# Summing the squares of a gated norm: two halves added on POOL, half the column sums on PE, and one indirect store fewer in each step

## The chip, the cores and the metric

The kernel runs on one core of a Trainium2 chip. The metric is device time in microseconds (us) of one launch; all weights and inputs are in HBM at its start. Before the change, three timed runs gave 1145.23, 1147.33 and 1150.87 us, median 1147.33. The profiled execution took 1150.65 us, its span 1148.9 us.

## The reference

One layer of a network over 16 sequences of 256 rows with 256 columns (4096 rows):

1. A Mamba-2 block: layer norm, projection to a gate z (512), to x, B and C (512, 128, 128) and to dt (8 heads); a causal convolution with 4 taps; the chunked state-space product, which gives y (512 columns); then the gated norm and the output projection, a layer norm and the residual. The change lies in the gated norm:

```python
yg = y * jax.nn.silu(z)
var = jnp.mean(yg * yg, axis=-1, keepdims=True)
y = yg * jax.lax.rsqrt(var + EPS) * norm_w
return jnp.einsum('ble,de->bld', y, out_proj_w)
```

2. A mixture of experts: a router picks 6 of 64 experts for each row (capacity 768 rows an expert), each expert is a SwiGLU of width 176, a shared SwiGLU of width 352 is added, and then comes a layer norm with a residual.

## The kernel before

Five engine programs are written out by hand and tied together by semaphores: `need(engine, name, b)` waits until the stage called `name` has been done for batch `b`, and each stage counts up its own semaphore.

**Phase A** (the Mamba block, the router, and the sending of rows to their experts) is a software pipeline over steps n = 0 to 20. One batch is one sequence of 256 rows, and in step n each engine works on several batches: batch n in its first stage, n-1 in projections, convolution and decay factors, n-2 in the product with the decays and the gating, n-3 in the output projection and its norms, n-4 in the router's logits, n-5 in the choice of experts. Every engine has a fixed order of work in a step (`mamba(n)` of each block). TensorE (PE), VectorE (DVE), ScalarE (ACT) and GpSimd (POOL) all take part.

The squares go like this. DVE writes y plus the skip term into `yg` (L1360), POOL multiplies `yg` by the gate, 512 columns at a time, twice (L579 for the upper half, L582 for the lower one), and ACT squares all 1024 columns into `sq` (L1214), all for batch n-2. In the next step PE sums the squares over the 512 channels. Channels lie on partitions, in four blocks of 128, so the sum is a matrix product with `sq` as the stationary operand and one column of ones moving (L818): four blocks for each of two groups of 128 rows, eight products a batch, accumulated in one column of `bank[5]` for each group. DVE reads that into `msE` (L1446) and forms `b_ve`, POOL makes `b_rst` of it (L573) and DVE adds the normed rows to x (L1473).

POOL also sends rows to experts. A batch has twelve indirect stores of 128 rows each, one for each of 2 row groups and 6 choices (`scatter`, L553), from `hx` to `x_rows` in HBM, at row numbers in `slot_i`. They are numbered q = 0 to 191 over all batches and are spread over the steps by

```python
steady, drain = min(n, NB - 1) - LATE, max(0, n - NB + 1)
return max(0, min(PACE * steady + 12 * drain, 12 * NB))
```

(`sent`, L538): the number sent by the end of step n, with LATE = 6 and PACE = 12. Within a step there are five places: two scatters at each of places 0 to 3, and what is left at place 4. POOL's order in a step is: place 0; `a_nb` of batch n (L493), which ACT needs for the normed rows `xn`; place 1; `b_rst` and `c_all` of batch n-3 (L573, L575); the two gate products of batch n-2 (L579, L582); places 2 and 3; `h_nb` of batch n-3 (L589), which needs ACT's `h_rst` (L1224); place 4; and the product of decays with `Gm` in the upper half of `M0` for batch n-1 (L596). What `sent(20)` leaves over follows step 20 (L601).

Two of the scatters wait for the zero fill of `x_rows`, which SP's queue writes from the start of the kernel on (L382): q = 0 for the near part of every expert's rows, and q = 24 for the far part (`st_far`, L549).

DVE's order around it: the decays of batch n-2 into `M1` times `Gm` (L1424; 1024 columns, both inputs in SBUF, after ACT's `a_exp5`, L1082), two taps groups (L1352) with the lower half of `M0` times `Gm` between (L1433), the norm's moments and `msE`, a third taps group, then `yg` of batch n-2 (L1360), the row update (L1473), moments for the router, the choice of experts, and the next step's first taps group.

From step 17 on PE also does the shared SwiGLU for batches 0 to 9, in free places of the last steps and after them.

**The end of phase A.** Every engine runs `phase_a_over` (L347), which waits until all 192 scatters have landed. SP then loads the first experts' rows (`xg`, L404), and PE transposes them.

**Phase B** runs the 64 experts in a pipeline (transposes, gate and up, down, and POOL's indirect adds into `y_rows`), and a last part adds the pieces up, norms and stores.

Of the kernel before, what the change touches and what calls it, by code (L numbers as in the profile page):

```python
# [25 lines left out]
ALU = mybir.AluOpType  # L26
# [3 lines left out]
P = 128  # L30
# [7 lines left out]
XT = DI // P  # L38
# [20 lines left out]
EO = 4  # L59
HRING = 7  # L60
LATE = 6
PACE = 12
NONE = -3.0e38
GONE = -3.2e38
DRAINED = 6
# [16 lines left out]
                a_BC=1, a_zs0=1, a_zs1=1, a_x=1),  # L82
    vector=dict(a_conv0=6, a_conv1=6, a_conv2=6, a_dtx=1, a_dt3=2, a_bias=2, a_parts=3, a_MA=1, a_MC=1, a_yd0=2,
                a_yd1=2, a_o1=4, a_o2=2, a_x1=2, a_hm=6, a_nm=6, a_lg=1, a_top=6, a_plA=4, a_plB=9),
    gpsimd=dict(a_nb=1, a_br=2, a_hb=1, a_yg0=1, a_yg1=1, a_MB=1),
)
PER = dict(
    tensor=dict(e_T_ps=KD, e_G_ps=3, e_tail=1, e_D_ps=2, s_U_ps=3, s_D_ps=1),
# [2 lines left out]
    gpsimd=dict(y_sum=1, y_rs=3),  # L91
# [6 lines left out]
def build(nc, T):  # L98
    ctx = ExitStack()
    with ctx:  # L100
# [3 lines left out]
        def sem(name):  # L104
            return ctx.enter_context(nc.semaphore(name))
# [4 lines left out]
        S = {name: sem(name) for name in ROUND}  # L110
# [22 lines left out]
        ones = sb("ones", [P, P])  # L133
# [15 lines left out]
        def sa(name, shape, dt=FP32):  # L149
            return sb(name, shape, dt, pa)  # L150
# [21 lines left out]
        a_nm, a_nb, h_nm, h_nb, a_ln, h_ln = (sa(n, [P, TPB]) for n in "a_nm a_nb h_nm h_nb a_ln h_ln".split())  # L172
# [15 lines left out]
        yg, sq = sa("yg", [P, XT, SEQ]), sa("sq", [P, XT, SEQ])  # L188
# [46 lines left out]
        bank = [ctx.enter_context(nc.psum_tensor(f"bank{i}", [P, 512], FP32)) for i in range(8)]  # L235
# [29 lines left out]
        def need(eng, name, i, n=None):  # L265

            if isinstance(i, int):
                if i < 0:
                    return
            k = ROUND[name]  # L270
            if name.startswith("a_"):
                eng.wait_ge(S[name], min(i, NB - 1) * k + (k if n is None else n))
                return
            wait(eng, S[name], i * k + ((k if n is None else n) + CREDIT * k))
# [35 lines left out]
        def batch(n, lag):  # L310

            return n - lag if 0 <= n - lag < NB else None
# [175 lines left out]
        def _(pool):  # L488
# [49 lines left out]
            def sent(n):  # L538

                steady, drain = min(n, NB - 1) - LATE, max(0, n - NB + 1)  # L540
                return max(0, min(PACE * steady + 12 * drain, 12 * NB))

# [15 lines left out]
            def scatter_slots(n, place):  # L558

                first, end = sent(n - 1) + 2 * place, sent(n)  # L560
                for q in range(first, end if place == 4 else min(end, first + 2)):
                    scatter(q)

            def mamba(n):
                scatter_slots(n, 0)
                b = batch(n, 0)
                if b:
                    first_factors(b)
                scatter_slots(n, 1)
                b = batch(n, 3)  # L570
                if b is not None:
                    need(pool, "a_o2", b)
                    pool.tensor_tensor(b_rst[:], b_ve[:], neghalf[:], ALU.pow).then_inc(S["a_br"], 1)  # L573
                    need(pool, "a_br", b, 1)
                    pool.tensor_tensor(c_all[:, bass.ts(b, TPB)], b_mv[:, :, 0], b_rst[:], ALU.mult).then_inc(S["a_br"], 1)  # L575
                b = batch(n, 2)
                if b is not None:
                    need(pool, "a_yd1", b)
                    pool.tensor_tensor(yg[:, 2:4, :].rearrange("p k l -> p (k l)"), yg[:, 2:4, :].rearrange("p k l -> p (k l)"),  # L579
                                       zs[b % 2][:, 2:4, :].rearrange("p k l -> p (k l)"), ALU.mult).then_inc(S["a_yg1"], 1)  # L580
                    need(pool, "a_yd0", b)
                    pool.tensor_tensor(yg[:, 0:2, :].rearrange("p k l -> p (k l)"), yg[:, 0:2, :].rearrange("p k l -> p (k l)"),  # L582
                                       zs[b % 2][:, 0:2, :].rearrange("p k l -> p (k l)"), ALU.mult).then_inc(S["a_yg0"], 1)
                scatter_slots(n, 2)
                scatter_slots(n, 3)
                b = batch(n, 3)
                if b is not None:
                    need(pool, "a_hr", b)
                    pool.tensor_tensor(h_nb[:], h_nm[:], h_rst[:], ALU.mult).then_inc(S["a_hb"], 1)  # L589
                scatter_slots(n, 4)  # L590
                b = batch(n, 1)
                if b is not None:
                    need(pool, "a_Gm", b)
                    need(pool, "a_exp3", b)
                    need(pool, "a_exp2", b)
                    pool.tensor_tensor(M0[:, NH // 2:, :], M0[:, NH // 2:, :], Gm[:, None, 0:SEQ].to_broadcast([P, NH // 2, SEQ]),  # L596
                                       ALU.mult).then_inc(S["a_MB"], 1)
# [79 lines left out]
        def _(pe):  # L677
            start(pe, "tensor")

            def mm(out, lhsT, rhs, first=True, last=True):  # L680
                return nc.tensor.matmul(out, lhsT, rhs, start=first, stop=last)  # L681
# [99 lines left out]
            def mamba(n):  # L781
                b = batch(n, 1)
# [7 lines left out]
                b = batch(n, 2)  # L790
# [3 lines left out]
                b = batch(n, 3)  # L794
                if b is not None:
# [7 lines left out]
                    for k in range(XT):  # L803
                        last = mm(bank[1][:, bass.ts(0, DM)], yg[:, k, bass.ts(0, P)], wo[:, k, :], k == 0, k == XT - 1)
                    last.then_inc(S["a_out0_ps"], 1)
                    for k in range(XT):
                        last = mm(bank[1][:, bass.ts(1, DM)], yg[:, k, bass.ts(1, P)], wo[:, k, :], k == 0, k == XT - 1)
                    last.then_inc(S["a_out1_ps"], 1)
                side(n, 0)
                b = batch(n, 3)  # L810
                if b is not None:
                    if b == 15:
                        need(pe, "a_lg", b - 2)
                    need(pe, "a_sq", b)
                    need(pe, "a_exp0", b + 1)
                    for t in range(TPB):
                        for k in range(XT):
                            last = mm(bank[5][:, t:t + 1], sq[:, k, bass.ts(t, P)], ones[:, 0:1], k == 0, k == XT - 1)  # L818
                    last.then_inc(S["a_ms_ps"], 1)
                b = batch(n, 5)  # L820
                if b is not None:
# [11 lines left out]
                b = batch(n, 1)  # L833
# [3 lines left out]
                b = batch(n, 2)  # L837
# [11 lines left out]
                b = batch(n, 0)  # L849
# [5 lines left out]
                b = batch(n, 4)  # L855
# [4 lines left out]
                b = batch(n, 1)  # L860
                if b is not None:
# [12 lines left out]
                    for k in range(XT):  # L874
                        last = rotate(bank[0][:, bass.ts(k, P)], xbc[b % 2][:, k, bass.ts(0, P)])
# [10 lines left out]
                b = batch(n, 4)  # L886
                if b is not None:
# [5 lines left out]
                    for t in range(TPB):  # L893
                        for dd in range(KD):
                            last = mm(bank[5][:, bass.ts(t, NE)], hT_all[:, dd, b * SEQ + t * P:b * SEQ + t * P + P],
                                      wg[:, dd, :], dd == 0, dd == KD - 1)
                    last.then_inc(S["a_lg_ps"], 1)
                b = batch(n, 1)
                if b is not None:
                    need(pe, "a_yd0", b - 1)  # L900
                    for k in range(XT):
                        last = rotate(bank[4][:, bass.ts(k, P)], xbc[b % 2][:, k, bass.ts(1, P)])
                    last.then_inc(S["a_xs1_ps"], 1)
                b = batch(n, 0)
                if b is not None:
                    need(pe, "a_xT", b)
                    for t in range(TPB):
                        for dd in range(KD):
                            last = mm(bank[2][:, bass.ts(t, NH)], xT[:, dd, bass.ts(t, P)], win[:, dd, DI + CD:DIN],
                                      dd == 0, dd == KD - 1)  # L910
                    last.then_inc(S["a_dt_ps"], 1)
                b = batch(n, 1)
# [4 lines left out]
                b = batch(n, 0)  # L917
                if b is not None:
                    project(0, bank[7]).then_inc(S["a_xbc0_ps"], 1)
                b = batch(n, 1)  # L920
# [768 lines left out]
```

## Time and profile before

| what | value |
|---|---|
| timed runs, median (lowest to highest) | 1147.33 us (1145.23 to 1150.87) |
| profiled execution | 1150.65 us, span 1148.9 us |
| phase A, to the last scatter's end on POOL | 515.1 us |
| phase B and the last part | from there to the end |
| busy over the span: PE, DVE, ACT, POOL | 93%, 55%, 49%, 62% |
| granted TensorE clock, mean | 0.967 |

The profile is one execution, with times from the span's start. Busy shares over the whole span mix the two phases, so the stretches are read one by one. In a timeline row the first number is the start, the second the length, then engine, line, operation and tiles, how often, and in brackets how long the engine sat idle before and what ended that ("issue" is time in which it waited for nothing that the profile shows). Several equal instructions in a row are merged into one, with their count.

### The profile page before, as it was taken

To read this page: it belongs to the slowest core of one execution; us is meant where nothing else is said; L and a number is where in the kernel's file an instruction comes from. 1 tells how busy PE (TensorE), PEld (TensorE's weight loads), DVE (VectorE), ACT (ScalarE), POOL (GpSimd) and SP (SyncE) were. 2 spreads that over 40 slices of the span, in tenths; PEclk is the share of its full clock that TensorE was granted. 3 is DMA by queue.
4 is the path that set the end of the run, shared out by engine and by line. 5 is a ranking of instruction groups with operands and counts; after the bars stand their busy time and mean duration, and the time that the engine had idled before them with its cause. 6 is when DMAs were issued, how large, how long until landed. Compare 5 with 4: busy or idle time off the path is not lost.

```text
span 1148.9 us, 22794 instructions
## 1 busy us (share of the span) xinstructions
PE 1067.2 (93%) x5889; PEld 818.9 (71%) x5890; DVE 633.5 (55%) x1846; ACT 566.5 (49%) x1263; POOL 712.7 (62%) x634
## 2 busy tenths in 40 slices
PE   6999999499999999898999999999999999999981
PEld 5788888388888877785666666666666667666761
DVE  4788999499999973313333443332333343433297
ACT  5987888288888855322323333332332233332143
POOL 3223268278888787770736876764583875765586
PEclk9999999799999998998999999999999999999895
DMA  9999999993222223334969998996897998997655
GB/s 328 396 383 385 355 303 297 303 305 117 87 76 84 79 87 119 129 127 133 216 132 196 221 217 205 209 229 134 190 178 178 202 235 187 204 219 119 129 170 178
DMA packets 145765, 230.90 MB, mean 201 GB/s; under 512 B 16032, under 2 KB 114464, under 8 KB 145568
## 3 DMA queue, kind: packets, MB, share of 16 engines
q1 hardware_dynamic: 103872, 168.88, 46.3%
q0 software_dynamic: 41824, 61.21, 27.5%
q8 instruction: 30, 0.49, 0.2%
q14 instruction: 39, 0.32, 0.1%
HBM read 91.58 MB, written 138.44 MB: 200 GB/s over the span
## 4 chain that ended last, share of the span: by engine, by line
PE 68%; SPq 16%; DVE 4%; issue 4%; POOL 3%; DMA 2%; ACT 2%; DVEq 0%; POOLq 0%; ACTq 0%
PE bank L681 47%; SPq L382 16%; PE bank L977 8%; PE bank L684 6%; PE bank L982 6%; DMA x_rows<-we_all 1%; POOL x_rows L553 1%; PE bank L698 1%; DVE c_st L1328 1%; POOL c_rs L667 0%; PE bank L703 0%; DVE cacc L1625 0%; DVE fin L1634 0%; DVE acc L1352 0%; DMA yb<-y_rows 0%
## 5 line engine op out<-in xcount | busy, mean ns | idle before, releaser
L624 POOL DMA_INDIRECT y_rows<-eo,rowid x220 | 341.0, 1550 | 207.2 <-issue 94.8
L681 PE MATMUL bank<-xgT,we_all 128*128 128x384 f32 (+1 forms) x1104 | 299.5, 426 | 4.0 <-DVE xgT L1567 3.1
L553 POOL DMA_INDIRECT x_rows<-hx,slot_i x192 | 199.9, 1041 | 74.7 <-issue 53.9
L681 PEld LDWEIGHTS bank<-xgT,we_all 128*128 128x128 f32 x1104 | 176.6, 188 | 94.4 <-issue 8.4
L681 PE MATMUL bank<-xT,win 128*128 128x256 f32 x640 | 152.9, 387 | 0.1
L1576 DVE TENSOR_TENSOR hid<-sg,bank 128x512 f32<-128x512 f32 x64 | 44.0, 688 | 176.7 <-PE bank L681 176.7
L681 PEld LDWEIGHTS bank<-xT,win 128*128 128x128 f32 x640 | 119.0, 194 | 15.4 <-issue 0.8
L1279 ACT ACTIVATE eo<-bank,wrow 128x256 f32<-128x256 f32 x128 | 53.8, 471 | 135.6 <-PE bank L982 114.3
L1352 DVE SCALAR_TENSOR_TENSOR acc<-bank,convp,acc 128x253 f32<-128x253 f32 (+2 forms) x288 | 116.1, 471 | 3.8 <-ACT acc L1111 3.8
L977 PE MATMUL bank<-we_all,hid 128*128 128x256 f32 x440 | 106.3, 381 | 2.0 <-DVE eo L1597 2.0
L977 PEld LDWEIGHTS bank<-we_all,hid 128*128 128x128 f32 x440 | 83.9, 191 | 28.1 <-issue 2.4
L1272 ACT ACTIVATE sg<-bank 48x512 f32<-48x512 f32 x64 | 37.8, 591 | 127.3 <-PE bank L681 127.3
L681 PE MATMUL bank<-hT_all,wsu 128*128 128x256 f32 (+1 forms) x384 | 87.1, 385 | 2.0 <-issue 2.0
L1270 ACT ACTIVATE sg<-bank 128x512 f32<-128x512 f32 x64 | 38.2, 597 | 94.4 <-PE bank L681 94.4
L681 PEld LDWEIGHTS bank<-hT_all,wsu 128*128 128x128 f32 (+1 forms) x384 | 70.5, 184 | 16.3 <-ACT eo L1279 2.6
L982 PE MATMUL bank<-we,hid 64*128 64x256 f32 x440 | 73.2, 411 | 0.0
L1567 DVE COPY xgT<-bank 128x512 f32<-128x512 f32 x64 | 44.3, 692 | 41.8 <-issue 18.6
L684 PE MATMUL bank<-ident,xg 128*128 128x128 f32 x440 | 63.6, 285 | 3.2 <-issue 2.1
L684 PEld LDWEIGHTS bank<-ident,xg 128*128 128x128 f32 x440 | 48.3, 144 | 24.7 <-issue 24.5
L1597 DVE TENSOR_SCALAR eo<-bank,wrow 128x256 f32<-128x256 f32 x64 | 30.7, 480 | 62.7 <-issue 51.0
L681 PE MATMUL bank<-wsd,s_hd 128*128 128x256 f32 (+1 forms) x192 | 50.1, 415 | 13.7 <-DVE s_hd L1373 13.7
L982 PEld LDWEIGHTS bank<-we,hid 64*128 64x128 f32 x440 | 44.1, 188 | 24.8 <-issue 21.6
(203 smaller groups left out, 1770.5 us busy)
## 6 DMA issues: line engine op xcount, KB each, us to landing
x_rows<-we_all SPq DMA_DIRECT2D x64, 642.0 KB, 19.3
xg<-x_rows SPq DMA_DIRECT2D x64, 481.5 KB
we_all<-in_we SPq DMA_DIRECT2D x64, 368.0 KB
x_rows<-we_all SPq DMA_DIRECT2D x64, 321.0 KB
y_rows<-we_all SPq DMA_DIRECT2D x2, 4864.0 KB, 36.4
we_all<-in_we SPq DMA_DIRECT2D x64, 128.0 KB
yb<-y_rows SPq DMA_DIRECT2D x32, 256.0 KB, 3.3
we<-in_we SPq DMA_DIRECT2D x128, 48.0 KB
```

Source lines behind the costliest of these rows:

```text
L382: sp.dma_start(x_rows[first:first + (j1 - j0) * P].rearrange("(p j) c -> p j c", p=P), blank[:, j0:j1]).then_inc(done, 16)
L553: pool.indirect_dma_start(x_rows, bass.IndirectOffsetOnAxis(ap=slot_i[f % HRING][:, k:k + 1], axis=0), hx[f % HRING][:, k // TOPK, :], Non ...
L624: pool.indirect_dma_start(y_rows[par], bass.IndirectOffsetOnAxis(ap=idx[:, j:j + 1], axis=0), src[:, j, :], None, bounds_check=YROWS - 1, ...
L681: return nc.tensor.matmul(out, lhsT, rhs, start=first, stop=last)
L684: return nc.tensor.transpose(out, in_, ident[:])
L977: return nc.tensor.matmul(bank[5 + j // 2][:, bass.ts(j % 2, DM)], hd[:, 0, bass.ts(j, P)], we[par][:, KD * GW:], start=j % 2 == 0, stop=F ...
L982: return nc.tensor.matmul(bank[5 + j // 2][:, bass.ts(j % 2, DM)], hd[at, 1, bass.ts(j, P)], we1[par][at, :], start=False, stop=True, skip ...
L1270: f(sg[par][:, 0, :], bank[2][:], ACT.Silu).then_inc(S["e_silu"], 1)
L1279: f(eo[d[2] % EO][:, j, :], bank[5][:, bass.ts(j, DM)], ACT.Copy, scale=wrow[d[2]][:, j:j + 1]).then_inc(S["e_eoa"], 1)
L1352: v.scalar_tensor_tensor(out=acc[:, k, s:], in0=src[:, k % 2 * SEQ:(k % 2 + 1) * SEQ - s], scalar=convp[:, k, KW - 1 - s:KW - s], in1=acc[ ...
L1567: v.tensor_copy(xgT[t[2] % 2][:, 1, :], bank[1][:]).then_inc(S["e_xTv"], 1)
L1576: v.tensor_tensor(hid[par][:, 0, :], sg[par][:, 0, :], bank[3][:], ALU.mult).then_inc(S["e_hid"], 1)
```

## The change

Three things. POOL gets one addition a batch, at the end of a step between place 4 of the scatters and the product into `M0`: it waits for ACT's squares of batch n-2 and adds the upper two blocks of `sq` to the lower two, in place, 512 columns. PE then waits for that addition (`a_sqs`) in place of the squares (`a_sq`), and sums two blocks in place of four: four products a batch in place of eight. And PACE is 11, so steps 7 to 15 send eleven scatters each and not twelve; place 4 has three of them and not four, and nine are left over for the steps after 15 and the end. The steps after 15 send twelve each, as before.

```diff
-PACE = 12
+PACE = 11
...
-    gpsimd=dict(a_nb=1, a_br=2, a_hb=1, a_yg0=1, a_yg1=1, a_MB=1),
+    gpsimd=dict(a_sqs=1, a_nb=1, a_br=2, a_hb=1, a_yg0=1, a_yg1=1, a_MB=1),
...
                 scatter_slots(n, 4)
+                b = batch(n, 2)
+                if b is not None:
+                    need(pool, "a_sq", b)
+                    pool.tensor_tensor(sq[:, 0:2, :].rearrange("p k l -> p (k l)"), sq[:, 0:2, :].rearrange("p k l -> p (k l)"),
+                                       sq[:, 2:4, :].rearrange("p k l -> p (k l)"), ALU.add).then_inc(S["a_sqs"], 1)
...
-                    need(pe, "a_sq", b)
+                    need(pe, "a_sqs", b)
                     need(pe, "a_exp0", b + 1)
                     for t in range(TPB):
-                        for k in range(XT):
-                            last = mm(bank[5][:, t:t + 1], sq[:, k, bass.ts(t, P)], ones[:, 0:1], k == 0, k == XT - 1)
+                        for k in range(2):
+                            last = mm(bank[5][:, t:t + 1], sq[:, k, bass.ts(t, P)], ones[:, 0:1], k == 0, k == 1)
                     last.then_inc(S["a_ms_ps"], 1)
```

## Rows read from the trace of the kernel before

**Rows 1.** Part 1 of the page: busy time of each engine.
```profile
PE 1067.2 (93%) x5889; PEld 818.9 (71%) x5890; DVE 633.5 (55%) x1846; ACT 566.5 (49%) x1263; POOL 712.7 (62%) x634
```
**Rows 2.** Busy time by stretch: one step, after the stall, start of phase B.
```profile
core 0: us, PE busy (x) PEld busy (x) DVE busy (x) ACT busy (x) POOL busy (x), PEclk, DMA share, GB/s
...
321.26:345.74 24.48, 24.48 (x178) 21.33 (x178) 23.44 (x75) 21.31 (x53) 19.99 (x19) 1.00 0.23 83
...
222.00:243.00 21.00, 16.29 (x99) 14.19 (x100) 12.83 (x49) 16.27 (x36) 15.93 (x19) 0.79 0.90 297
...
523.50:533.00 9.50, 8.39 (x26) 5.48 (x27) 1.68 (x6) 1.79 (x3) 0.00 (x0) 0.64 0.42 123
```
**Rows 3.** Timeline of POOL in one steady step, from one product into M0 to the next.
```profile
315.63 2.38 POOL L596 TENSOR_TENSOR M<-M,Gm 128x1024 f32<-128x1024 f32 x1
318.17 1.80 POOL L553 DMA_INDIRECT x_rows<-hx,slot_i  x1 [0.17 <-issue]
...
325.86 0.20 POOL L575 TENSOR_TENSOR c_all<-b_mv,b_rst 128x2 f32<-128x2 f32 x1
327.19 1.28 POOL L579 TENSOR_TENSOR yg<-yg,zs 128x512 f32<-128x512 f32 x1 [1.13 <-DVE yg L1360]
328.42 1.27 POOL L582 TENSOR_TENSOR yg<-yg,zs 128x512 f32<-128x512 f32 x1
...
335.25 0.99 POOL L553 DMA_INDIRECT x_rows<-hx,slot_i  x1 [0.29 <-issue]
...
340.10 2.37 POOL L596 TENSOR_TENSOR M<-M,Gm 128x1024 f32<-128x1024 f32 x1
```
**Rows 4.** Timeline of DVE in the same step.
```profile
315.44 3.66 DVE L1424 TENSOR_TENSOR M<-M,Gm 128x1024 f32<-128x1024 f32 x1 [0.30 <-ACT M L1082]
...
321.36 1.21 DVE L1433 TENSOR_TENSOR M<-M,Gm 128x1024 f32<-128x1024 f32 x1
...
326.25 0.86 DVE L1360 SCALAR_TENSOR_TENSOR yg<-xbc,dsk,bank 128x256 f32<-128x256 f32 x2
```
**Rows 5.** Waits of SP's queue, 440 to 530 us: us in total, times, longest.
```profile
SPq L351 <- DMA x_rows<-hx,slot_i: 79.2, 2, 61.2
```
**Rows 6.** Timeline of POOL and then PE at the end of phase A.
```profile
514.11 0.97 POOL L553 DMA_INDIRECT x_rows<-hx,slot_i  x1 [0.31 <-issue]
...
518.52 2.86 PE L681 MATMUL bank<-wsd,s_hd 128*128 128x256 f32 x12 [1.10 <-DVE s_hd L1373]
523.48 0.88 PE L684 MATMUL bank<-ident,xg 128*128 128x128 f32 x6 [2.09 <-issue]
```
**Rows 7.** Groups of POOL, 221.5 to 515.2 us: busy, mean ns | idle before.
```profile
L553 POOL DMA_INDIRECT x_rows<-hx,slot_i x168 | 173.6, 1033 | 68.1 <-issue 47.3 <-DMA x_rows<-we_all 20.3 <-ACT M L1076 0.3
...
L579 POOL TENSOR_TENSOR yg<-yg,zs 128x512 f32<-128x512 f32 x9 | 11.5, 1273 | 8.5 <-DVE yg L1360 8.5
```
**Rows 8.** Timeline around the fill's end: POOL, then ACT in both steps.
```profile
221.62 1.01 POOL L553 DMA_INDIRECT x_rows<-hx,slot_i  x1 [20.26 <-DMA x_rows<-we_all]
...
223.92 0.21 POOL L493 TENSOR_TENSOR a_nb<-a_nm,a_rs 128x2 f32<-128x2 f32 x1
...
236.72 0.19 POOL L589 TENSOR_TENSOR h_nb<-h_nm,h_rst 128x2 f32<-128x2 f32 x1 [1.64 <-ACT h_rst L1224]
237.44 0.99 POOL L553 DMA_INDIRECT x_rows<-hx,slot_i  x1 [0.53 <-issue]
...
224.16 1.09 ACT L1176 ACTIVATE xn<-x_all,a_nb,a_rs 128x256 f32<-128x256 f32 x2 [19.44 <-POOL a_nb L493]
...
331.44 1.06 ACT L1214 ACTIVATE sq<-yg 128x1024 f32<-128x1024 f32 x1
```
**Rows 9.** Timeline of PE in the same step: the column sums and what follows.
```profile
319.94 1.84 PE L681 MATMUL bank<-ones,sq 128*128 128x1 f32 x16
321.64 0.27 PE L681 MATMUL bank<-chosen,tri_strict 128*128 128x256 bf16 x1
```
**Rows 10.** Group of POOL's additions of 512 columns in the last part: busy, mean ns.
```profile
L660 POOL TENSOR_TENSOR rest<-yb 128x512 f32<-128x512 f32 x16 | 20.6, 1286 | 10.1 <-DMA yb<-y_rows 9.9
```

## The prediction

> **What bounds the kernel now.** I read the busy table first, then stretches, then one step engine by engine, and last the place where phase A hands over to phase B. PE is busy 93% of the span [rows 1], and in a steady step of phase A for all 24.48 us of it, at the full granted clock; DVE is busy 23.44 us there, ACT 21.31, POOL 19.99 [rows 2]. So PE seems to be the bound, and a cheaper sum on PE a gain.
>
> Two further views say otherwise. POOL's busy time leaves out the 0.30 us before each scatter: from one product into `M0` to the next (315.63 to 340.10, 24.47 us) the one real hole is 1.13 us, before the first gate product, waiting for DVE's `yg` [rows 3]. And that wait belongs to a ring. DVE's product into `M1` (start 315.44) takes 3.66 us where the same shape takes 1.21 later; it ends at 319.10, 1.09 after POOL's product into `M0` (315.63 + 2.38 = 318.01) [rows 3, 4]. The two do not run side by side: DVE's waits for POOL's. From there DVE works without a hole to the end of `yg` at 327.11, POOL's gate product starts at 327.19, and 12.91 us later POOL starts the next product into `M0`. The ring is 2.38 + 1.09 + 8.01 + 0.08 + 12.91 = 24.47 us, as long as PE's step. What little slack it has is the 0.29 us after `h_nb`, against 0.17 where no wait came before [rows 3].
>
> The second view is the end of phase A. SP waits for the scatters' landing, 61.2 us in one wait [rows 5]. POOL sends scatters up to 515.08, each 0.97 us and 0.31 before it, 1.28; PE ends its shared work at 521.4 and starts on the experts at 523.48, when the rows are loaded [rows 6]. So phase B starts when POOL has sent its 192nd scatter. Between the release of q = 24 at 221.62 and 515.08 POOL sends 168 of them, and its holes that are waits for another engine are small: 8.5 us before the gate product [rows 7], 1.64 once at `h_nb` [rows 8]. **For the end of phase A POOL is the bound from 221.62 on**, and the release itself is set by the fill's DMA (POOL waits 20.26 us for it [rows 8]).
>
> **The change, part by part.** *PE's sums.* The sixteen records of eight products take from 319.94 to 321.64 [rows 9], 1.70 us, so four products save 0.85 a batch, 13.6 us over sixteen. Before 221.62 any saving only lengthens POOL's wait for the fill, so it is worth nothing. After it, the saving shortens a step only if the ring lets it: I take 0.
>
> *POOL's additions.* The same addition on the same shape stands in the last part, 1.29 us each [rows 10]; two gate products in a row start 1.23 us apart [rows 3]. With the product into `M0` right behind it I take 1.24; the ends differ by 0.5 us over nine. Seven of the sixteen (batches 0 to 6) come in steps 2 to 8, before the fill's end, and are hidden by that wait. Nine (batches 7 to 15, steps 9 to 17) come after: 9 x 1.24 = **+11.2 us**.
>
> *PACE.* It makes no scatter go away. Before the release 24 are sent either way, afterwards 168 either way; nine move from inside the steps to the end, so a step's POOL work stays equal (one scatter of 1.28 out, one add of 1.24 in) and the end gets longer. This is the same +11.2, seen from the other side. Rings hold: `hx` has seven buffers, and batch b's last scatter is still sent by step 16 for b = 8, three steps ahead of its reuse. DMA traffic is equal, and SP's queue gets nothing new.
>
> *The shifted stall.* `sent(8)` is 22 and not 24, so q = 24 is now the first of place 1 in step 9 and no longer of place 0: `a_nb` of batch 9 goes ahead of the stall. That takes 0.21 and a gap of 0.17 out of the time after it, and ACT, which today sits 19.44 us for `a_nb`, goes on meanwhile [rows 8]. `h_rst` then comes before POOL gets to `h_nb` (which is 2 scatters, `b_rst`, two gate products and 4 scatters after the release), so the 1.64 us wait and the longer restart after it (0.53 in place of 0.17) go: -0.38 - 1.64 - 0.36 = **-2.4**.
>
> *Gaps.* With PE ahead, ACT's `h_rst` is no longer just in time; the 0.29 after `h_nb` becomes 0.17 in steps 10 to 15: 6 x 0.12 = **-0.7**. The ring itself becomes 24.47 - 0.12 - 1.28 + 1.24 = 24.31 us; PE could do 24.48 - 0.85 = 23.63 and will wait.
>
> *The new waits.* POOL's add waits for ACT's squares; behind it stand the product into `M0` and, through it, DVE and PE. The squares end at 332.50 and POOL comes by at about 338.8: covered by 6 us of scatters [rows 3, 8]. If that cover went, up to 6 us a step would be the price. PE's sum waits for the add; it starts at 319.94, the add would end at about 315.6: 4.3 us of cover [rows 3, 9]. ACT's next squares still wait for PE's sum, which is no later.
>
> *The start of phase B.* PE now waits some 8 us more before the experts. It already starts on a lowered clock (0.64 from 523.5 to 533, so 3.4 us lost; after the 15 us hole 0.79 over 21 us, 4.4 us lost [rows 2]): 0 to +1, I take 0.
>
> Sum: +11.2 - 2.4 - 0.7 = +8.1. On the profiled execution 1150.65 + 8.1 = 1158.8; that one is 3.3 above the median, so for the median 1147.33 + 8.1 = **1155.4 us**. Bounds: if nothing is recovered, 11.2 plus 1 for the clock, 1159.5; if on top of the recovered 3.1 all 8.5 us of POOL's waits for `yg` close [rows 7], 8.1 - 8.5 = -0.4, 1146.9.
>
> **A rule against the row.** What decides whether those 8.5 us close is who goes first, DVE's `M1` or POOL's product, since they do not run side by side. The row: DVE's started 0.19 us earlier, at 315.44, and POOL's ran through in 2.38 all the same, right behind its scatter, while DVE's took three times its length [rows 3, 4]. The Trainium skill (SBUF — State Buffer, "Who interferes with whom") says that whoever issues first gets the shared pair for the whole instruction and the other blocks. The row does not bear that out for this pair, though the starts of the records need not be the moment of issue.
>
> **The rivals.**
> 1. *DVE slips in between the add and the product.* DVE's `M1` would come about 0.5 us before the product's start, during the add. If it goes next, it ends 1.09 after the add; POOL then needs 2.38 and the rest up to `c_all`, 326.06 - 315.63 = 10.43 less 0.81 of a scatter no longer stretched (1.80 against 0.99), 9.6 [rows 3], and 12.91 - 0.12 - 1.28 + 1.24 = 12.75 to the next add's end: 1.09 + 9.6 + 12.75 = 23.4, below PE's 23.63. Then PE sets the step, and six steps (10 to 15) save 0.85 each, 5.1 in place of 0.7: +3.7, 1151.0. For it: a boundary between two POOL instructions behind DVE's start, which today's order does not have. Against it: the gate products follow each other with no visible gap. By the rule of the Trainium skill this is what would happen: DVE waits for the add alone, and then holds off the product.
> 2. *All of POOL's waits close*: 1146.9, as above. It needs DVE ahead by 1.13 in each step, more than rival 1 gives.
> 3. *PE is the bound right through, and it gets faster*: all sixteen savings reach the end, 1147.33 - 13.6 = 1133.7. Its place is the hand-over: it decides once PE's shared work, and not the last scatter, ends phase A. For it, PE's 24.48 of 24.48; against it, the scatters running on to 515.08 with SP behind them.
> 4. *PE waits for the add*, in place of the squares: it needs POOL 4.3 us later against PE than today. One us a step, nine times, would make 1155.4 + 9 = 1164. For it: PE's own earlier pace; against it: POOL gets to the add earlier too.
>
> **How the numbers follow.** My forecast 0.65 (its own range 1153 to 1160), rival 1 0.20, rival 2 0.08, rival 3 0.04, rival 4 0.03. A measurement of this kernel tells some 0.5% from no change, 5.7 us: 1141.6 to 1153.1 is "same". Slower: 0.65 + 0.03 = 0.68; same: 0.20 + 0.08 = 0.28; faster: 0.04. The range 1149 to 1160 takes in rival 1 and the upper bound and leaves out rivals 2 to 4, 0.15.
>
> **What would show it.** Right: PE's sums as 8 records in 0.85 us; POOL's adds of about 1.25 us straight before the product into `M0`; steps from 250 to 390 us still about 24.3 us long, with new holes on PE there; `M1` still about 3.6 us or more; `a_nb` of batch 9 before the stall, which still ends near 221; the last scatter's end near 523 and the first expert transposes near 531. Wrong: steps of 23.6 us with `M1` at 1.2 (rival 1), a last scatter at or before 515 (rivals 2 and 3), PE waiting for POOL's add (rival 4).

## The result, and the profile after

The changed kernel takes 1156.05 us (median of 7 runs, 1153.73 to 1157.9) against 1147.33 (7 runs): ratio 1.0073, 95% interval 1.0056 to 1.009, so 0.73% slower. The prediction was 1155.4, range 1149 to 1160, with 0.68 on slower. The profiled execution took 1155.42 us, its span 1153.7. Lines below the edit moved: the new addition is L594, the product into `M0` L601, DVE's product into `M1` L1429, its `yg` L1365, PE's helper L686.

Part 1 of the page after:

```profile
PE 1059.5 (92%) x5745; PEld 810.2 (70%) x5762; DVE 637.6 (55%) x1846; ACT 566.4 (49%) x1263; POOL 733.0 (64%) x650
```

Against [rows 1] POOL is busy 20.3 us more (16 additions of 1.29 would be 20.6) and PE 7.7 less, where sixteen sums shorter by 0.89 (1.84 to 0.95) would make 14: part of what PE was spared shows up elsewhere as busy. PE's timeline at one batch's column sums:

```profile
198.54 0.95 PE L686 MATMUL bank<-ones,sq 128*128 128x1 f32 x8
199.35 0.27 PE L686 MATMUL bank<-chosen,tri_strict 128*128 128x256 bf16 x1
```

Eight records, 0.81 us to the next instruction, against sixteen and 1.70 in [rows 9]. Now POOL through one steady step (start, length, then as in [rows 3]):

```profile
282.45 1.29 POOL L594 TENSOR_TENSOR sq<-sq 128x512 f32<-128x512 f32 x1
283.69 2.37 POOL L601 TENSOR_TENSOR M<-M,Gm 128x1024 f32<-128x1024 f32 x1
286.22 1.81 POOL L553 DMA_INDIRECT x_rows<-hx,slot_i  x1 [0.17 <-issue]
...
293.59 0.20 POOL L575 TENSOR_TENSOR c_all<-b_mv,b_rst 128x2 f32<-128x2 f32 x1
295.24 1.28 POOL L579 TENSOR_TENSOR yg<-yg,zs 128x512 f32<-128x512 f32 x1 [1.45 <-DVE yg L1365]
...
306.76 1.29 POOL L594 TENSOR_TENSOR sq<-sq 128x512 f32<-128x512 f32 x1
308.00 2.37 POOL L601 TENSOR_TENSOR M<-M,Gm 128x1024 f32<-128x1024 f32 x1
```

and DVE at that step's end:

```profile
307.56 3.90 DVE L1429 TENSOR_TENSOR M<-M,Gm 128x1024 f32<-128x1024 f32 x1
311.38 2.42 DVE L1357 SCALAR_TENSOR_TENSOR acc<-bank,convp,acc 128x255 f32<-128x255 f32 x6
```

The step is 308.00 - 283.69 = 24.31 us long; the addition costs 1.24 start to start. `M1` starts at 307.56, while the addition runs, and still ends 1.09 after POOL's product (308.00 + 2.37 = 310.37, 311.46), as before. The ring of [rows 3, 4] is intact, one addition in, one scatter out. In the windows view (columns as in [rows 2]) the same step and the start of phase B read

```profile
283.69:308.00 24.31, 24.05 (x169) 20.43 (x169) 23.59 (x75) 21.27 (x53) 19.94 (x21) 1.00 0.21 75
...
526.70:537.00 10.30, 8.71 (x34) 6.17 (x34) 2.79 (x9) 2.94 (x5) 0.00 (x0) 0.73 0.52 140
```

PE still looks busy 24.05 of 24.31 us, with x169 in place of x178 and a step only 0.17 shorter: a busy figure near the step is no proof of a bound ("all three, old places" below shows the same instructions in 23.51).

POOL around the fill's end:

```profile
216.26 0.99 POOL L553 DMA_INDIRECT x_rows<-hx,slot_i  x1 [15.45 <-DMA x_rows<-we_all]
...
231.15 1.29 POOL L594 TENSOR_TENSOR sq<-sq 128x512 f32<-128x512 f32 x1
234.11 2.36 POOL L601 TENSOR_TENSOR M<-M,Gm 128x1024 f32<-128x1024 f32 x1 [1.67 <-ACT M L1081]
...
253.87 0.19 POOL L589 TENSOR_TENSOR h_nb<-h_nm,h_rst 128x2 f32<-128x2 f32 x1 [0.53 <-ACT h_rst L1229]
254.59 0.99 POOL L553 DMA_INDIRECT x_rows<-hx,slot_i  x1 [0.53 <-issue]
```

The release is the moment at which the fill has landed and POOL sends q = 24. `a_nb` is ahead of the stall, as predicted, and POOL then gets to the product 16.2 us after the release (before, 20.65): in that step nine scatters stand behind the release and not twelve, and the addition is new. But now ACT's `a_exp2` is late there (1.67), and one step on `h_rst` (0.53). POOL's groups from 216 to 521 us, to be read beside [rows 7]:

```profile
L553 POOL DMA_INDIRECT x_rows<-hx,slot_i x168 | 177.0, 1054 | 62.8 <-issue 46.5 <-DMA x_rows<-we_all 15.5 <-DVE r L1529 0.9
L601 POOL TENSOR_TENSOR M<-M,Gm 128x1024 f32<-128x1024 f32 x8 | 18.9, 2368 | 1.7 <-ACT M L1081 1.7
L594 POOL TENSOR_TENSOR sq<-sq 128x512 f32<-128x512 f32 x9 | 11.6, 1292 | 0.1
L579 POOL TENSOR_TENSOR yg<-yg,zs 128x512 f32<-128x512 f32 x9 | 11.5, 1274 | 9.8 <-DVE yg L1365 9.8
```

And the end of phase A, POOL and then PE:

```profile
519.97 0.97 POOL L553 DMA_INDIRECT x_rows<-hx,slot_i  x1 [0.30 <-issue]
...
512.82 2.86 PE L686 MATMUL bank<-wsd,s_hd 128*128 128x256 f32 x12 [1.11 <-DVE s_hd L1378]
526.77 1.54 PE L689 MATMUL bank<-ident,xg 128*128 128x128 f32 x6 [11.09 <-DMA xg<-x_rows]
```

**Where the time went.** "The experts start" means the start of PE's first transposes of expert rows. From the release to the last scatter's end POOL takes 520.94 - 216.26 = 304.7 us; before, 515.08 - 221.62 = 293.5 [rows 6, 8]: +11.2. The experts start 5.83 us after that end and PE has waited 11.09 for their rows. Before, they started 8.4 after POOL's end but only 2.10 after PE's last shared product (521.38 to 523.48, "issue" [rows 6]): there PE was the later of the two, and POOL had 8.4 - 5.83 = 2.6 us to spare. So from the release to the experts it is 310.5 against 301.9, +8.6; from there on 626.9 against 625.4, +1.5. This pair's release is 5.4 earlier, so the spans differ by 4.8; the profiled execution of before lay 3.3 above its median and that of after 0.6 below, which makes the 8.7 us of the medians. Single profiles of one kernel differ by a few us: against a second profile of the kernel before (below, "before again"), POOL's stretch is longer by 9.6 us (304.68 against 295.04) and the one up to the experts by 6.8.

### The profile page after: what moved, and what is told of

Its sections match the earlier page's. It is cut to its first block, busy times and chain, and to the rows that moved or that the text cites. A ratio compares the mean times of both kernels' runs of the same rounds, so it can differ in the third digit from the quotient of the medians.

```text
span 1153.7 us, 22538 instructions
## 1 busy us (share of the span) xinstructions
PE 1059.5 (92%) x5745; PEld 810.2 (70%) x5762; DVE 637.6 (55%) x1846; ACT 566.4 (49%) x1263; POOL 733.0 (64%) x650
## 4 chain that ended last, share of the span: by engine, by line
PE 47%; DVE 3%; issue 2%; POOL 2%; DMA 1%; ACT 1%; DVEq 0%; SPq 0%; ACTq 0%; POOLq 0%
PE bank L686 29%; PE bank L982 8%; PE bank L987 6%; PE bank L689 5%; POOL x_rows L553 1%; DVE c_st L1333 1%; DVE cacc L1630 0%; POOL c_rs L672 0%; DVE fin L1639 0%; DMA xg<-x_rows 0%; DMA yb<-y_rows 0%; ACT cn L1309 0%; DMA x_rows<-hx,slot_i 0%; DVE c_mv L1337 0%; DVE c_nm L1341 0%
## 5 line engine op out<-in xcount | busy, mean ns | idle before, releaser
L686 PE MATMUL bank<-xgT,we_all 128*128 128x384 f32 (+1 forms) x1104 | 299.9, 427 | 3.2 <-DVE xgT L1572 1.4
L553 POOL DMA_INDIRECT x_rows<-hx,slot_i x192 | 203.6, 1060 | 69.2 <-issue 52.8
L686 PEld LDWEIGHTS bank<-xgT,we_all 128*128 128x128 f32 x1104 | 178.0, 190 | 92.8 <-issue 6.2
L686 PE MATMUL bank<-xT,win 128*128 128x256 f32 x640 | 154.2, 389 | 0.0
L686 PEld LDWEIGHTS bank<-xT,win 128*128 128x128 f32 x640 | 119.7, 195 | 15.7 <-issue 0.7
L686 PE MATMUL bank<-hT_all,wsu 128*128 128x256 f32 (+1 forms) x384 | 87.1, 385 | 2.0 <-issue 2.0
L686 PEld LDWEIGHTS bank<-hT_all,wsu 128*128 128x128 f32 (+1 forms) x384 | 70.5, 184 | 16.1 <-ACT eo L1284 2.4
L686 PE MATMUL bank<-wsd,s_hd 128*128 128x256 f32 (+1 forms) x192 | 49.8, 413 | 15.6 <-DVE s_hd L1378 15.6
```

Source lines behind the costliest of these rows:

```text
L553: pool.indirect_dma_start(x_rows, bass.IndirectOffsetOnAxis(ap=slot_i[f % HRING][:, k:k + 1], axis=0), hx[f % HRING][:, k // TOPK, :], Non ...
```

## The experiments

The table sets each profile against its own release, since the release itself differs from run to run and chip to chip (some of the chips gave 1147 for the kernel before, others 1140). "Against before" compares with runs of the kernel before on the same chip: the difference of the medians, and the ratio of all runs with its 95% interval. The other columns are in us; those with a plus count from the release, and "step" is the time from one product into `M0` to the next. The expectations give some totals as plain times; these were set for a chip that gives 1147 for the kernel before, and are read as differences.

| kernel | against before, us (ratio, 95%) | release | last scatter's end | last shared product's end | experts start | step |
|---|---|---|---|---|---|---|
| before | | 221.6 | +293.5 | +299.8 | +301.9 | 24.46 |
| after | +8.7 (1.0056 to 1.009) | 216.3 | +304.7 | +299.4 | +310.5 | 24.31 |
| after again | +8.3 (1.0063 to 1.0088) | 217.0 | +304.4 | +299.4 | +310.3 | 24.30 |
| add, PACE 12 | +8.3 (1.0055 to 1.0081) | 219.8 | +302.7 | +308.9 | +311.0 | 25.56 |
| PACE 11 alone | +8.2 (1.0066 to 1.0092) | 218.0 | +305.0 | +299.1 | +310.7 | 24.45 |
| half the sum | -3.2 (0.9943 to 0.9978) | 219.7 | +294.0 | +299.5 | +301.6 | 24.35 |
| before again | +1.2 (0.9995 to 1.002) | 218.4 | +295.0 | +301.6 | +303.7 | 24.46 |
| add on DVE | -2.0 (0.9969 to 0.9989) | 210.3 | +293.3 | +300.2 | +302.3 | 24.43 |
| relief alone | +3.1 (1.0017 to 1.0039) | 210.5 | +293.7 | +303.8 | +305.9 | 24.45 |
| both | +0.8 (0.9993 to 1.0019) | 211.0 | +292.3 | +299.6 | +301.7 | 24.4 |
| all three | +6.6 (1.0034 to 1.0067) | 216.8 | +300.2 | +309.2 | +311.3 | 25.8 |
| add on POOL, relieved | +3.5 (1.002 to 1.0047) | 218.5 | +293.9 | +303.7 | +305.8 | 24.8 |
| all three, old places | -5.8 (0.9925 to 0.9957) | 210.7 | +287.2 | +295.1 | +297.2 | 23.56 |
| add on DVE, beside it | -2.1 (0.9962 to 0.9998) | 210.3 | +293.1 | +297.0 | +299.1 | 24.4 |

In every row the experts start at the later of two times: the last scatter's end + 5.7 to 6.0 us, or the last shared product's end + 2.1.

**After again**, unaltered:

> The changed kernel, unaltered, beside the others. Both theories: 1153 to 1158 us. It is there for a second profile. The fill of x_rows let POOL go at 221.6 us before and at 216.3 after the change, 5.4 earlier; I expect that time to move by some us between executions of one kernel (214 to 224 here), and POOL's time from the release to the last scatter's end to stay where it was, 304 to 306 us, against 293 to 294 of the kernel before.

Measured 1155.89 against 1147.61. The profile repeats the first one within 0.3 us from the release to the experts.

**The addition with PACE 12**, the changed kernel with one edit:

```diff
-PACE = 11
+PACE = 12
```

> The changed kernel with PACE back at 12: the add on POOL and the four products stay, the nine scatters go back into the steps. Theory P (POOL's serial work from the fill's release on sets when the experts start): the same work in another place, so steps of about 25.6 us (24.3 plus one scatter of 1.28), a shorter end, and a total within 3 us of the changed kernel, 1153 to 1159. Theory E (PE's step is the bound and its 0.85 us arrives; the loss is the nine scatters left to the end): without the tail the gain shows, below 1145.

Measured 1155.89: neither better nor worse than with PACE 11. The step is 25.56, one addition longer than 24.31. DVE's `M1` and PE at the end of phase A:

```profile
317.75 5.16 DVE L1429 TENSOR_TENSOR M<-M,Gm 128x1024 f32<-128x1024 f32 x1
```
```profile
525.82 2.86 PE L686 MATMUL bank<-wsd,s_hd 128*128 128x256 f32 x12 [1.11 <-DVE s_hd L1378]
```

`M1` is stretched to 5.16 by a POOL that comes a whole addition later, and PE's shared work ends at 528.68, so PE and no longer POOL starts phase B late. What follows: PACE 11 does not save the additions, it only chooses where they are paid, in the steps (then PE is late) or behind them (then POOL is).

**PACE 11 alone**, the kernel before with PACE 11 and no addition:

> The kernel before with PACE 11 and nothing else: no add, eight products. Theory P: PE's step of 24.46 us stays, POOL idles 1.28 us more in each, and nine scatters are sent later: the last scatter 8 to 11 us later than before, of which about 2.6 are hidden since PE was not ready for the experts that much earlier; 1152 to 1157. If the loss were the adds alone, with PACE worth nothing, 1146 to 1149. Theory E: the tail costs 9 x 1.28 = 11.5, 1156 to 1160.

Measured 1155.81, as slow as the whole change, although nothing is added. DVE's `M1`, then POOL's gate products by groups:

```profile
310.24 2.45 DVE L1424 TENSOR_TENSOR M<-M,Gm 128x1024 f32<-128x1024 f32 x1 [0.39 <-ACT M L1082]
```
```profile
L579 POOL TENSOR_TENSOR yg<-yg,zs 128x512 f32<-128x512 f32 x9 | 11.4, 1271 | 12.2 <-DVE yg L1360 12.2
```

The step stays at 24.45: DVE now waits for ACT and POOL for DVE (12.2 us, against 8.5 [rows 7] and 9.8 in the two profiles of before), while the nine scatters run behind the steps. The two parts of the change are therefore not costs that add up: each alone costs 8.2 to 8.3 us and both together 8.3 to 8.7.

**Half the sum**, the kernel before with four products in place of eight and no addition, so that the upper two blocks of squares are left out of the sum:

```diff
-                        for k in range(XT):
-                            last = mm(bank[5][:, t:t + 1], sq[:, k, bass.ts(t, P)], ones[:, 0:1], k == 0, k == XT - 1)
+                        for k in range(2):
+                            last = mm(bank[5][:, t:t + 1], sq[:, k, bass.ts(t, P)], ones[:, 0:1], k == 0, k == 1)
```

> The kernel before with four products in place of eight and no add: it leaves the upper two blocks of the squares out of the sum. PE's saving of 0.85 us a batch alone, with nothing put on POOL, PACE 12. Theory P: steps of 24.3 to 24.4 us, since POOL and DVE's ring does not get shorter, and a total of 1145.5 to 1147.5, 0 to 2 us less than before. Theory E: steps of 23.6 us and 0.85 x 9 = 7.7 us less after the release, 1138 to 1141.

Measured 1144.42, 3.2 us under before. The step is 24.35 and the experts start at +301.6, against +301.9 and +303.7 in the two profiles of before. The total missed the narrower forecast by about a microsecond; by the profile 0.3 to 2.1 us of it lie between the release and the experts, and the rest was not placed. Of PE's saving of 13.6 us by itself, some 3 arrive (2.5 to 6.5 by the interval).

**Before again**, unaltered, as a yardstick for single profiles:

> The kernel before, unaltered, for a second profile. From the fill's release to the last scatter's end 293 to 294 us, from the release to the first expert transposes 301.5 to 302.5, and PE's last shared product 2.1 us ahead of these (PE is the later of the two). The release itself may differ by 5 us and more from the first profile's 221.6; if it lies at 219 or above on a chip where kernels with PACE 11 lay at 216 to 218, the changed place of the waiting scatter gives 2 to 3 us back, otherwise it is spread.

Measured +1.2 us, no difference, yet its release came 3.2 us earlier and its experts started 1.8 later after the release than in the first profile, outside the range that was expected. POOL's waits for `yg` from the release to the last scatter are longer too, in the same kernel:

```profile
L579 POOL TENSOR_TENSOR yg<-yg,zs 128x512 f32<-128x512 f32 x9 | 11.4, 1271 | 9.8 <-DVE yg L1360 9.8
```

Differences of that size between two profiles prove nothing.

**The addition on DVE**: the kernel before, PACE 12, with PE's half sum and the addition at the end of DVE's step instead of POOL's.

```diff
+                b = batch(n, 2)
+                if b is not None:
+                    need(dve, "a_sq", b)
+                    v.tensor_tensor(sq[:, 0:2, :].rearrange("p k l -> p (k l)"), sq[:, 0:2, :].rearrange("p k l -> p (k l)"),
+                                    sq[:, 2:4, :].rearrange("p k l -> p (k l)"), ALU.add).then_inc(S["a_sqs"], 1)
```

> The addition of the two halves on DVE, at the end of its step, in place of POOL; four products, PACE 12. It computes all of the reference. Theory: the experts start at the later of POOL's last scatter + 5.8 us and PE's last shared product + 2.1 us; and DVE's M1 waits 2.4 us a step for POOL's M0 product anyway, so 0.6 us more on DVE costs nothing. POOL's ring stays: steps of 24.35 us as in e3_half_the_sum, POOL 293 to 295 us from the release to the last scatter, total 1143.5 to 1147. Rival: DVE was full (23.4 of 24.5 us busy), so each step gets 0.6 us longer: 1150 to 1153.

Measured 1138.30 against 1140.32. On DVE the addition takes 0.68 us, and off POOL the whole loss is gone. But the step is still 24.43: the ring through POOL stands as before, and so most of PE's saving stays unused. (The cut shows the addition alone; PE's side is as in the change.)

**Relief alone**: the kernel before, with the two small products `a_nb` and `h_nb` on ACT, and POOL's scatters in places of 3, 3, 2, 2 and 2 to fill the gap.

```diff
-                first, end = sent(n - 1) + 2 * place, sent(n)
-                for q in range(first, end if place == 4 else min(end, first + 2)):
+                at = (0, 3, 6, 8, 10, 12)
+                first, end = sent(n - 1) + at[place], sent(n)
+                for q in range(first, end if place == 4 else min(end, sent(n - 1) + at[place + 1])):
...
+                    need(act, "a_nr", b)
+                    for t in range(TPB):
+                        f(a_nb[:, t:t + 1], a_nm[:, t:t + 1], ACT.Copy, scale=a_rs[:, t:t + 1]).then_inc(S["a_nb"], 1)
```

(and the same for `h_nb`; both are taken out of POOL's order)

> The kernel before with POOL relieved and nothing taken from PE: the two small products a_nb and h_nb go to ACT, and each step sends 3, 3, 2, 2, 2 scatters at its five places in place of 2, 2, 2, 2, 4, so that one leaves the ring. Eight products, PACE 12. Theory: POOL gets 4 to 8 us ahead, but PE's step is still 24.46 us and PE was the later of the two at the start of the experts (by 2.6 us): 1145 to 1148, no more than 2 us gained. If POOL alone were the bound, as I had it in the prediction: 1139 to 1143.

Measured 3.1 us slower, a miss. POOL's groups show why nothing was won in the steps:

```profile
L584 POOL TENSOR_TENSOR M<-M,Gm 128x1024 f32<-128x1024 f32 x8 | 18.8, 2353 | 15.4 <-ACT M L1064 15.3
```

POOL is no longer behind; it waits 15.3 us for ACT's `a_exp2`. The loss is PE's: its shared work ends at +303.8 against +299.8 and +301.6 in the two profiles of before, though the steady step is 24.45. It arises right behind the release, where six scatters in place of four now stand ahead of `b_rst` when the stall ends: the first product into `M0` starts at +22.5, after 3.89 us of waiting for `a_exp2` (before, +20.7 and +21.7), and the step behind it takes 25.5. That the six scatters are the cause is argued from this trace and was not tested by itself.

**Both**, the addition on DVE with that relief:

> Both together: the addition on DVE with four products on PE, and POOL relieved as in e6_relief_alone. Theory (ring and PE are co-bounds, neither pays alone): steps of 23.6 us, set by PE, 0.75 us less a step and some 6 to 8 us less up to the experts: 1138 to 1142, less than the sum of the two alone would say. Rival: DVE becomes the bound, with M1 waiting 2.4 us and the add: steps of 24.3 to 24.5, 1144 to 1147.

Measured 1141.12 against 1140.32, no difference. Step 24.4, DVE with no idle time ahead of `M1`, PE waiting 0.57 us a step for DVE's `dtx`. The rival, DVE as the next bound, held.

**All three**: both, with the new places only from step 10 on, and ACT taking `a_exp5` (for DVE's `M1`) ahead of `a_exp2` (for POOL's product).

```diff
-                    need(act, "a_dec_ps", b, 4)
-                    first_decays(2, bank[6], "a_exp2")
...
+                    need(act, "a_dec_ps", b, 4)
+                    first_decays(2, bank[6], "a_exp2")
```

> e7_both with two things mended that its trace showed: the places 3, 3, 2, 2, 2 hold from step 10 on only (in step 9 they put six scatters ahead of b_rst after the stall), and ACT makes the decays that DVE's M1 needs (a_exp5) ahead of those that POOL's product needs (a_exp2), so that M1 comes first and runs in 1.2 us in place of 2.4. Theory (each engine of the ring and PE have to get shorter together): steps of 23.6 us set by PE, the experts 5 to 8 us earlier after the release than before (294 to 297), a total 4 to 8 us under the kernel before. Rival: DVE or ACT is the next bound at 24.3 us, within 2 us of e5_add_on_dve.

Measured 6.6 us slower, a plain miss. A step takes 25.8 us. POOL and DVE in one:

```profile
314.10 3.48 POOL L584 TENSOR_TENSOR M<-M,Gm 128x1024 f32<-128x1024 f32 x1 [2.77 <-ACT M L1064]
```
```profile
301.31 0.88 DVE L1467 SCALAR_TENSOR_TENSOR x_all<-bank,b_rst,x_all 128x256 f32<-128x256 f32 x2 [2.10 <-POOL c_all L567]
314.13 1.22 DVE L1418 TENSOR_TENSOR M<-M,Gm 128x1024 f32<-128x1024 f32 x1
```

`M1` is down to 1.22, but POOL now starts its product late and stretched, has six scatters to send before `b_rst` and `c_all`, and DVE waits 2.10 us for them: a new ring through the same two engines.

**The addition on POOL, relieved**: the changed kernel with PACE 12, the two small products on ACT, the new places from step 10 on, and ACT's exchange.

> The change's own addition on POOL and four products, PACE 12, with the relief of e9_all_three (a_nb and h_nb on ACT, places, ACT's order). Theory: the nine additions cost POOL 11.2 us after the release; the relief takes off 0.9 a step and the holes before the gate products close, so POOL is full at 23.6 to 23.9 us a step and ends about where it did before: the total is 0 to 5 us under the kernel before, and 2 to 5 above e9_all_three. If the addition itself were the harm, whatever POOL has else to do: 5 to 9 us above the kernel before.

Measured 3.5 us slower, a miss: 0 to 5 under was forecast. POOL itself did what was hoped: its scatters end at +293.9, as before, with nine additions more in the time. But steps go between 24.2 and 25.2 (24.8 in the mean), and PE ends its shared work at +303.7. From 240 to 390 us PE waits 5.4 us in all, over five steps, for DVE's taps (`acc`), so DVE is the late one; its `M1` takes 1.73 to 2.33 there, against 1.22 in "all three".

**All three, old places**: "all three" with one line undone.

```diff
-                at = (0, 3, 6, 8, 10, 12) if n >= 10 else (0, 2, 4, 6, 8, 12)
+                at = (0, 2, 4, 6, 8, 12)
```

> DVE adds the halves, ACT does the products into a_nb and h_nb and takes a_exp5 before a_exp2, all twelve scatters a step at the old places (2, 2, 2, 2 and 4). Theory (the ring through b_rst and c_all made e9 slow, because six scatters stood ahead of b_rst in place of four): DVE no longer waits 2.1 us a step for POOL's c_all, steps of 23.6 to 24.2 us, the experts' first transposes 296 to 300 us after the release, total 2 to 6 us under the kernel before. Rival (with ACT's swap POOL's product waits some 2.8 us a step for a_exp2 whatever the places are): steps of 24.4 us or more, the experts 301 us or more after the release, total from 2 us under to 4 us over.

Measured 1133.70 against 1139.46, 0.59% faster; the theory's three numbers came in (the step, 23.56, just below its range; the experts at +297.2; the total at -5.8). One step in the windows view, and POOL and DVE at its end:

```profile
283.81:307.38 23.57, 23.51 (x169) 20.45 (x169) 21.74 (x76) 22.01 (x57) 18.23 (x18) 1.00 0.23 85
```
```profile
304.11 2.86 POOL L584 TENSOR_TENSOR M<-M,Gm 128x1024 f32<-128x1024 f32 x1 [1.27 <-ACT M L1064]
```
```profile
303.52 1.22 DVE L1418 TENSOR_TENSOR M<-M,Gm 128x1024 f32<-128x1024 f32 x1
304.88 2.43 DVE L1346 SCALAR_TENSOR_TENSOR acc<-bank,convp,acc 128x255 f32<-128x255 f32 x6
```

DVE's wait for `c_all` is gone with the two scatters. DVE goes first, POOL's product waits in its place, where POOL has slack, and no engine but PE fills the step: 23.51 us for 169 instructions. Here PE's shorter sum reaches the step, 24.46 - 23.56 = 0.90.

**The addition on DVE, beside it**, on the same chip:

> The version with DVE's add alone, unaltered, on the same chip as the run beside it: both theories say 2 to 3 us under the kernel before, as in its first run (ratio 0.9979), steps of 24.43 us and the experts about 302 us after the release.

Measured 1137.39, -2.1 us, close to the -2.0 of its first run; its interval (0.9962 to 0.9998) does not meet that of "all three, old places" (0.9925 to 0.9957), though only by a little. Its experts start at +299.1 and not near +302: in this profile PE's shared work ends 3.2 us earlier than in the first one of the same kernel. "All three, old places" is the best version found: 5.8 us under the kernel before on its chip, where the changed kernel, on other chips, lay 8.3 to 8.7 above it.

## Why the prediction was right, point by point

- *POOL, not PE, ends phase A; PE's saving is worth 0.* Held for the changed kernel: there POOL alone starts phase B, with PE waiting 11.09 us. It did not hold for the kernel before, where PE was the later one (the missing term below). "Half the sum" gives the saving's worth without POOL's load: 3.2 us of the 13.6. That it is worth 0 under that load is argued from PE's 11.09 us of waiting; no run had the addition on POOL together with the full sum.
- *Nine additions, +11.2.* Held: nine of them, 1.24 start to start.
- *PACE is the same cost seen from the other side.* Held, shown by "add, PACE 12" and "PACE 11 alone": each by itself costs the same as both.
- *The ring stays, 24.31 us.* Held (24.29 to 24.41 in the five steady steps). Its stretch rose, `M1` from 3.66 to 3.90.
- **The step that failed: the shifted stall and the gaps, -3.1 us recovered.** What was named did come: `a_nb` went ahead of the stall, the wait at `h_nb` in the step of the stall is gone, and the gap behind `h_nb` in the steady steps is 0.17. But I did not ask what was late next, and new waits took most or all of it back. POOL reaches the first product 4.5 us sooner after the release, and ACT's `a_exp2` is not ready (1.67 of waiting); in the next step `h_rst` is late (0.53, and 0.53 in place of 0.17 behind it). Waits for `yg` are 9.8 us, against 8.5 and 9.8 in the two profiles of before, so they did not close, and that they rose is not shown. On POOL the net of the additions, the recoveries and the new waits is +11.2 against the first profile of before and +9.6 against the second, not +8.1: of the 3.1, between 0 and 1.6 came through.
- **The term that was missing, -2.6 us.** I had the experts wait for the last scatter alone. In [rows 6] they start 2.09 us after PE's own last product with "issue" and no DMA as the releaser: PE was the later one, and 2.6 us of POOL's lateness cost nothing. In the second profile of before the slack is of the same size (8.65 - 5.83 = 2.8). By luck it nearly cancelled the failed step, so the total was better than its working.
- *Phase B, taken at 0 of 0 to 1.* It is 1.5 us longer in this pair (626.9 against 625.4; 626.4 in "after again", 624.6 to 625.9 in the other profiles). 0.66 of that stands in the first transposes, 1.54 against 0.88, and there the granted clock is the reason (after, then before, columns as in [rows 2]):

```profile
526.77:528.31 1.54, 1.53 (x6) 1.14 (x6) 0.00 (x0) 0.59 (x1) 0.00 (x0) 0.50 0.45 138
523.48:524.36 0.88, 0.87 (x6) 0.63 (x6) 0.00 (x0) 0.30 (x1) 0.00 (x0) 0.96 0.00 0
```

After 11.09 us without work PE starts at 0.50, its level of 1.2 GHz; before, after 2.09 us, at 0.96, nearly all at 2.4. But the kernel before falls to 0.50 a moment later and stays there longer: over the first 10.3 us its mean is 0.67, and after the change 0.73. The second set of transposes ends 9.89 us after the start now (535.62 + 1.04) and 10.59 before (533.03 + 1.04), so the lost 0.66 is made up by then. The 1.5 us arise later and were not traced; "PACE 11 alone", with the same 1.54, takes 625.4.
- *The release unchanged.* Open. With PACE 11 on the slower chips it came at 216.3, 217.0 and 218.0; with PACE 12 at 216.8 to 221.6 in six profiles. They overlap, though on the one chip that ran both it came at 217.0 and 218.0 against 219.7 and 219.8. +8.6 and +1.5 make +10.1 from the release on, the medians +8.7.
- *Rival 1, DVE slips in between addition and product.* Fell: `M1` started during the addition, 0.44 us before the product, and POOL's product ran in 2.37 all the same. The rule of the Trainium skill (SBUF — State Buffer, "Who interferes with whom"), that issue order decides which of the two blocks, does not describe this row if the starts of the records are the order of issue. In "all three, old places" POOL's product comes out of a wait for ACT, DVE's started 0.59 earlier, and there the row agrees with it: DVE takes 1.22 and POOL's 2.37 becomes 2.86.
- *Rival 2, all of POOL's waits close:* fell, those for `yg` are still 9.8 us. *Rival 3, PE bound right through:* fell here; PE fills the step once POOL's ring is taken out of the way, and that version is 5.8 us faster than the kernel before and 3.7 faster than the addition on DVE, not 13.6. *Rival 4, PE waits for the addition:* not in the steady steps, but once behind them, and again in "after again":

```profile
407.24 1.05 PE L686 MATMUL bank<-ones,sq 128*128 128x1 f32 x8 [2.10 <-POOL sq L594]
```

It cost nothing at the end, since PE later waited 11.09 us for the rows.

What stays open: which of the three edits of the best version could be left out (ACT's exchange was not tried without the two small products on ACT), and whether the addition on POOL would do with the old places too.

## What to carry to other kernels

Before moving work off the busiest engine, follow one step round from engine to engine and add up the ring: an engine busy for 24.48 of 24.48 us did not hold this step alone, and work moved from it onto the ring was paid in full. Where two engines meet at a hand-over, read what ended each one's wait and price the later one; the other's slack is part of the sum. When a stall or a load is moved, name what is late next: here four of the reliefs tried ran into a new wait or a new ring, and only the version with no engine but PE full in the step carried the saving into the step.

## What the runs showed of the hardware that was not expected

- Two large products of DVE and POOL on SBUF tiles do not overlap, and the starts of the records do not tell who goes first. Right behind another POOL instruction, POOL's ran at full length though DVE's record began 0.44 us earlier; in "all three" POOL's record began 0.03 us earlier, after a wait of 2.77, and it was the one stretched (3.48), while DVE's took 1.22.
- PE's busy time in a step does not shrink with its bound: the same 169 instructions show 24.05 us where another ring holds the step and 23.51 where PE does.
- The start of the experts follows the later of two chains to within 0.3 us in all fourteen profiles: 5.7 to 6.0 us after the last scatter's end, 2.1 after PE's last shared product.
